# Identity products on TensorE in the three gaps of a top-2 gating stage

**Profiler page.** How to read it: one execution, slowest core, us unless ns; L and a number is a source line. 1 busy time by engine, 2 the same in 40 slices (tenths; PEclk the granted TensorE clock), 3 DMA queues, 4 the chain that set the end, 5 groups by cost and what they waited for, 6 DMA issues and landing times.

```text
span 859.9 us, 15940 instructions
## 1 busy us (share of the span) xinstructions
PE 742.4 (86%) x3736; PEld 400.2 (47%) x3736; DVE 667.7 (78%) x1913; ACT 461.0 (54%) x1343; POOL 492.0 (57%) x495
## 2 busy tenths in 40 slices
PE   0696659999999999999999999999986379999994
PEld 0572234444444444444444444444564256676662
DVE  7899929999999999999999999999676922222220
ACT  0387936666766666666666666666532402222221
POOL 9210067777777777777777777775000024556653
PEclk9997969999999999999999999999998569999998
DMA  9347623334434434434444333346144547655551
GB/s 194 75 109 199 184 57 105 105 105 130 130 107 133 132 107 131 133 107 142 124 120 135 112 109 104 104 104 114 50 158 160 167 150 194 142 113 102 98 104 14
DMA packets 56892, 104.50 MB, mean 122 GB/s; under 512 B 11735, under 2 KB 29491, under 8 KB 56605
## 3 DMA queue, kind: packets, MB, share of 16 engines
q0 software_dynamic: 28560, 65.87, 29.7%
q1 hardware_dynamic: 26943, 37.85, 15.4%
q10 hardware_dynamic: 1352, 0.34, 0.2%
HBM read 83.24 MB, written 19.58 MB: 120 GB/s over the span
## 4 chain that ended last, share of the span: by engine, by line
PE 38%; DVE 28%; issue 12%; DMA 7%; ACT 7%; DVEq 3%; POOL 2%; ACTq 1%; POOLq 0%; SPq 0%
PE ps L1453 7%; PE ps L1567 6%; PE ps L1586 6%; PE ps L1439 5%; PE ps L1431 5%; DVE big L1132 4%; DVE big L1100 4%; DVE big L1105 4%; DVE big L1103 3%; DVE big L1109 3%; ACT big L840 3%; DMA out_dram<-big,sidx 2%; ACT big L793 2%; DMA x<-in_x_dram 2%; DMA big<-node_tab,big 2%
## 5 line engine op out<-in xcount | busy, mean ns | idle before, releaser
L643 POOL DMA_INDIRECT big<-node_tab,big x185 | 197.7, 1069 | 56.3 <-issue 43.9
L1453 PE MATMUL ps<-big,onehot 128*64 128x256 f32 x1480 | 200.3, 391 | 14.8 <-ACT onehot L851 13.2
L1439 PE MATMUL ps<-wf,big 128*128 128x512 f32 x370 | 201.5, 627 | 2.8 <-DVE big L1078 2.3
L840 ACT ACTIVATE big<-big 128x128 f32<-128x128 f32 x555 | 181.0, 391 | 12.9 <-DVE big L1100 12.8
L1453 PEld LDWEIGHTS ps<-big,onehot 128*64 128x64 f32 x1480 | 93.8, 136 | 157.8 <-issue 111.0
L633 POOL DMA_INDIRECT big<-edge_tab,idx x144 | 135.9, 944 | 43.9 <-issue 23.8
L1132 DVE TENSOR_TENSOR big<-big,ps 128x512 f32 x185 | 125.5, 678 | 1.3 <-DVE big L1132 0.4
L1105 DVE TENSOR_TENSOR big<-ps,big 128x384 f32<-128x384 f32 x185 | 101.4, 548 | 0.0
L674 POOL DMA_INDIRECT big<-y_tab,eidx x35 | 34.3, 980 | 108.5 <-DVE eidx L1291 98.2
L820 ACT COPY big<-ps 128x128 f32<-128x128 f32 x47 | 12.5, 265 | 150.6 <-PE ps L1423 147.7
L686 POOL DMA_INDIRECT out_dram<-big,sidx x35 | 55.4, 1583 | 59.0 <-ACT big L937 23.8
(11 more groups left out here) (264 smaller groups left out, 1107.8 us busy)
## 6 DMA issues: line engine op xcount, KB each, us to landing
big<-in_L_ffn_w_dram SPq DMA_DIRECT2D x32, 512.0 KB, 5.0
big<-zero SPq DMA_DIRECT2D x1, 5120.0 KB, 31.3
big<-node_tab,big POOLq DMA_INDIRECT x185, 3.6
edge_tab<-big SPq DMA_DIRECT2D x1, 2380.0 KB
big<-edge_tab,idx POOLq DMA_INDIRECT x144, 2.4
x<-in_x_dram SPq DMA_DIRECT2D x1, 2240.0 KB
node_tab<-big SPq DMA_DIRECT2D x10, 224.0 KB
out_dram<-x SPq DMA_DIRECT2D x10, 224.0 KB
```

The source lines that it names most:

```text
L643: nc.gpsimd.indirect_dma_start(xg[:, slot, :, :].rearrange("p a c -> p (a c)"), None, node_tab, bass.IndirectOffsetOnAxis(ap=rec_u[:, m4, ...
L840: ins = nc.scalar.activation(msg[:, t, 5 + i, :], msg[:, t, 8, :], ACT.Copy, scale=rec[:, m4, t, R_U + i:R_U + i + 1])
L1439: mm(ps[:, t % 2, :], h[:, b, 128 * t:128 * t + 128], wf2[:].rearrange("p g c -> p (g c)"), start=True, stop=False)
L1453: ins = mm(ps[COLS * half:COLS * half + COLS, 2 + t, 256 * part:256 * part + 256], lanes, msg[:, t, 4 * half + 2 * part:4 * half + 2 * par ...
```

**Timings so far.**

| what | value |
|---|---|
| median of 3 runs | 859.92 us (858.34 to 860.37) |
| profiled execution, its own time | 861.64 us |
| its span in the trace | 859.9 us |
| mean granted TensorE clock over the span | 0.955 |
| TensorE busy (PE) | 742.4 us, 86% |
| VectorE busy (DVE) | 667.7 us, 78% |

**Reference program.**

```python
x = x + graph_layer(layernorm(x), ...)                     # 1250 x 512
# then x = x + ffn(layernorm(x)):
raw_gates = softmax(einsum('bnd,de->bne', x, w_gating))    # 16 experts
mask_1 = one_hot(argmax(raw_gates)); mask_2 = one_hot(argmax(raw_gates * (1 - mask_1)))
pos1 = cumsum_exclusive(mask_1) * mask_1                   # place in the expert
pos2 = (cumsum_exclusive(mask_2) + count(mask_1)) * mask_2
# places past the capacity are dropped, and the gates are scaled to sum to 1
expert_inputs  = einsum('bnd,bnec->ebcd', x, dispatch)
hidden         = relu(einsum('ebcd,edh->ebch', expert_inputs, w1))
expert_outputs = einsum('ebch,ehd->ebcd', hidden, w2)
output         = einsum('ebcd,bnec->bnd', expert_outputs, combine)
```

**Patch.** A helper `stay_awake(count)` issues `count` products of the 128x128 f32 identity with itself into PSUM bank 7, which nothing else uses by then. It is called three times in TensorE's program: 40 products ahead of line 1535 (after a wait until ScalarE has read bank 7 for the last time), 38 between line 1539 and line 1540, and 20 after line 1546. TensorE works in the order of its program, so the work behind a burst begins when the burst is through.

```diff
+            def stay_awake(count):
+                for _ in range(count):
+                    mm(ps[:, 7, 0:128], ident[:], ident[:], start=True, stop=True)
+
+            pe.wait_ge(s_sread, NC)
+            stay_awake(40)
             pe.wait_ge(s_lateconst, 1)
             pe.wait_ge(s_masks, 1)
             ...
             ins.then_inc(s_cum, 1)
+            stay_awake(38)
             for a in range(2):
                 pe.wait_ge(s_eoh, a + 1)
             ...
             ins.then_inc(s_einv, 1)
+            stay_awake(20)
```

**Forecast.** The prediction took TensorE at half clock, alternating with VectorE in the gating, as the bound. Terms -3.5 - 2.6 + 0.7 gave -5.4 us; with 0.7 us taken off that gain it forecast 855.2 us, range 852.3 to 860.3.

**Outcome.** The edit hardly moved the run time (-0.37%).

With the three bursts the kernel took 857.53 us (median of 20 runs, 853.45 to 859.64), against 860.5 us before on the same chip (median of 20 runs, 857.01 to 863.85). The ratio is 0.9963, with a 95% interval from 0.9947 to 0.9978: about 3.2 us, and between 1.9 and 4.6 us, faster.

What follows compares the result with a forecast made beforehand.

Steps and rivals of the forecast that it cites:

- a loss forecast for the first burst: Ahead of line 1535: 11.4 us of products in a 9.69 us gap, counts 1.7 us late, 1.0 won back, net loss 0.7.
- The price of a burst: In all three bursts: an identity product costs 0.22 us at full clock, so 38 take 8.4 us and just fit 8.54.
- the 5 us assumed: In the first burst: the clock rises 5 us after it begins, so about 11 products run at half clock, 29 at full.
- every TensorE operation of the gating lay on the path to the end: In the gating: VectorE and TensorE take turns, so each TensorE operation, all at half clock, counts toward the end; no size given.
- about 3.5 us sooner after its start: Line 1543: needs 4.4 us at full clock, but its second half is ready only after 686.45 us, so 3.5 us gained.
- The third burst: a gain smaller than forecast: Before the first experts: 4.4 us of products fit a 4.72 us gap; transposes and line 1567 behind give back 2.6 us.
- the 0.7 us taken off: In the experts: most of the gain reaches the end, less 0.7 us for scatters starting sooner among the weight loads.
- The route to slower: In the gating: clock stays at half through the bursts, 98 products take 43 us in 23 us of gaps, about 880 us; slower 0.13.

**Why the prediction was right, and which of its steps missed.**

The forecast was 855.2 us, 4.7 us below before, within 852.3 to 860.3; measured were 857.53 us and 3.2 us (1.9 to 4.6). The direction and the cause were right, and the gain came out at two thirds of the forecast. Some of that is luck: a loss forecast for the first burst did not come, and it made up for gains behind it that were smaller than forecast.

**The main cause is TensorE's clock in the gating**, the stretch from the last group of line 1517 to the product of the second tile of tokens with its expert. Before the change the granted clock in it was 0.50, its lower level of 1.2 GHz, from 660 to 704 us. With the bursts it was 1.00, or 2.4 GHz, from 2.3 us after the first burst began. Where it held through the gating, the one-hot products (line 1543 before) took 5.66 us from first to last in place of 8.81, and the stretch from the first transposes of tokens to the second tile's product 5.19 in place of 7.43; the whole gating took 37.8 us and not 42.9. With the last burst alone left out the first tile's product took 3.63 us again, where it took 1.99 with all three; in that execution the clock had fallen shortly before, and nothing raised it.

**The price of a burst was right.** An identity product was put at 0.22 us at full clock; 38 of them took 8.73 us, 0.23 each, and they left 0.78 us of their gap.

**The first burst: a wrong loss, and no gain behind it.** It was forecast to overrun its gap by 1.7 us and to win 1.0 us back in the counts, a net loss of 0.7 us. It took 10.2 us, not 11.4, as the clock rose 2.3 us after the burst began and not the 5 us assumed, and the counts began no later than before (11.31 against 11.34 us after the last group of line 1517 began). The counts did shrink, from 2.07 to 1.12 us, but VectorE had work of its own meanwhile in either kernel and never waited for them, so only 0.14 us of it was gained: not every TensorE operation of the gating lay on the path to the end, as the forecast had it. The burst is not even needed for the ones behind it: with the first burst left out the kernel took 857.32 us (ratio 0.9956, 0.9924 to 0.9987), since the second burst raised the clock in its own gap.

**The step that failed: the one-hot products of line 1543 end "about 3.5 us sooner after its start".** They come in two halves, and TensorE waits between them until VectorE has made the second half of the one-hot tables. The forecast had weighed only a clock that never rises against one that stays up. In the execution where it stayed up the step held, with 3.15 us. In the change run a second time the clock rose as expected and then fell again, at 681.7 us, in that wait, a pause of 0.75 us. The second half took 4.54 us and not 2.45, and of the 3.15 us 1.07 were left; the gating took 40.06 us. In all, the clock fell in that pause or 0.3 us behind it in three of four traces with the pause open and the first burst in place: one of the two of the change itself, and those with the last burst left out and with the wait for the stores of the normed rows moved away. With three products put into the pause it held, the gating took 37.67 us, and the mean granted clock of the runs was 0.978, against 0.975 and 0.974 for the change and its repeat; with three more ahead of the first half it held again, with 37.77 us and 0.979. That the pause brings the fall about is likely from these traces, and they are too few to prove it. Among the 20 runs of the change, the 8 with a mean clock of 0.977 or more took 855.8 us on average, the other 12 took 858.4 us; that mean is taken over the whole span and does not tell where the clock fell, as an execution with the pause filled, whose clock held through the gating, had 0.975. Nor do the times tell: with the pause filled the ratio was 0.9957 (0.9937 to 0.9977), against 0.9963 (0.9947 to 0.9978). The Trainium skill, in its page "TensorE: Matmul & The Clock Gate", section "A second HAM failure mode: psum-queue depth-cycling", tells of a bf16 kernel in which TensorE idles briefly between groups of products, often enough that the clock swings between its two levels. The execution in which the clock fell agrees, with a pause of 0.75 us behind one of 0.58; the one in which it held, with 0.76 us behind 0.78, does not.

**The third burst: a gain smaller than forecast.** Behind it the transposes and the first tile's product were to give back 2.6 us. From the end of the one-hot products to the second tile's product the kernel before took 12.15 us. With the clock held it took 10.37 us with the change, and 10.22 and 10.17 in the two kernels with the pause filled, so 1.8 to 2.0 us were given back. Most of it is the first tile's product, 1.99 for 3.78 us. The first tile's transposes, 0.63 for 1.09 us, won nothing, because TensorE then waited for the second tile's tokens in either kernel, 0.51 us before and 0.68 after:

```profile
698.48 1.12 PE L1554 MATMUL ps<-ident,big 128*128 128x128 f32 x4 [0.51 <-DMA big<-y_tab,eidx]
```

```profile
691.00 0.66 PE L1562 MATMUL ps<-ident,big 128*128 128x128 f32 x4 [0.68 <-DMA big<-y_tab,eidx]
```

**The experts: more was handed back than the 0.7 us taken off** for scatters that start sooner. From the second tile's product to the end the kernel before took 155.58 us in its one trace. The two traces of the change took 156.82 and 157.73 us, and the two with the pause filled 158.16 and 156.54. Only the kernel without the third burst, which enters the experts at half clock as before, kept 155.29. Part of it can be seen on TensorE's timeline as waits for ScalarE, which itself waits for scatters to land. They add up to 1.38 us in the kernel before, 1.68 and 2.49 in the two traces of the change, and 2.12 and 1.70 with the pause filled, so they account for 0.3 to 1.1 us. The largest single one, in the trace with three products in the pause, and the one of the kernel before:

```profile
732.65 0.44 PE L1587 MATMUL ps<-ident,big 128*128 128x128 f32 x2 [2.12 <-ACT big L931]
```

```profile
739.18 0.44 PE L1577 MATMUL ps<-ident,big 128*128 128x128 f32 x2 [1.38 <-ACT big L931]
```

So these four traces have 1.0 to 2.6 us more in the experts' stretch than the one of the kernel before. Why an earlier start should make it longer was not isolated. The sum by traces is then -5.1 + 1.2 = -3.9 us where the clock held, and -2.9 + 2.2 = -0.7 us in the execution where it fell; the measured 3.2 us lies between them, nearer to the first. That does not fit a clock that falls in three executions of four, for which the two sums would average to some 1.5 us. How often the clock falls in the change itself is not known from its two traces, and both sums lean on a single trace of the kernel before.

**The route to slower did not come about.** It was the clock staying at half through the bursts, as it had through 8.81 us of one-hot products, with 880 us. The clock rose in every trace. In every burst that began at half clock it rose within 3.6 us.

**What stays open** is the part of the stores of the normed rows, for which the token gathers also wait. With the clock held their last landing and the indices came within 0.03 us of each other in two traces (684.98 and 684.95 us with the change; 687.19 and 687.17 with three products in the pause), so in these they would be the next bound of the gating; in the third such trace the indices came last. With that wait taken away (other rows of the same size gathered) the kernel took 855.89 us, ratio 0.9937 (0.9913 to 0.996), below the change's, but in its one trace the clock had fallen and the gating, at 40.36 us, was no shorter.

**What to carry to other kernels.**

Where another engine and TensorE take turns, look at the granted clock of that stretch before counting what its products cost: filler in TensorE's idle time brought the product of the first tile from 3.78 to 1.99 us here, provided that it ends when the real work is ready. Try filling the short pauses too, and trace several executions: the same program had a gating of 37.8 us in one and of 40.1 us in another. Count as gain only what the next engine was waiting for: here halving the counts gave 0.14 us, and a part of the rest was handed back in the experts' stretch.

**What the runs showed of the hardware.**

In the change run again the clock fell in a pause of 0.75 us, after 20 us at full clock in which TensorE had one other pause, of 0.58 us. The same program, with pauses of 0.78 and 0.76 us, kept the clock up in another execution. Three kernels without that pause kept it up through the gating too, one trace each. In the kernel before, 8.81 us of one-hot products, with TensorE's records back to back, did not raise the clock from 0.50; every burst of identity products that began at half clock raised it, 2.0 to 3.6 us after it began (nine bursts in seven traces). So whether the clock stands or falls differed between executions of the same program, and with it 2 us of the gating.
